# Causal scores in three fp32r passes over split queries and keys

### What is the reference?

```python
QKV = inputs @ Wqkv_w.T + Wqkv_b                       # inputs: 32 x 256 x 128
QKVh = QKV.reshape(b, s, 3, NHEAD, HEAD_DIM).transpose(0, 3, 2, 1, 4)
Q, K, V = (QKVh[:, :, 0], QKVh[:, :, 1], QKVh[:, :, 2])
scores = jnp.einsum('bhqd,bhkd->bhqk', Q, K) / math.sqrt(HEAD_DIM)
scores = scores + mask[None, None]                     # -inf for later keys
m = jnp.max(scores, axis=-1, keepdims=True)
z = jnp.exp(scores - m)
S = z / (jnp.sum(z, axis=-1, keepdims=True) + ghost.reshape(1, -1, 1, 1))
A = jnp.einsum('bhqk,bhkd->bhqd', S, V)
A = A.transpose(0, 2, 1, 3).reshape(b, s, NHEAD * HEAD_DIM)
return A @ Wo_w.T + Wo_b
```

### Which lines change?

Queries and keys are no longer evicted by DVE as fp32. ACT writes their rounded fp32r part (`q_hi`, `k_hi`, with the bias), DVE writes what is left (`q_lo`, `k_lo`), and TensorE takes three fp32r matmuls for each block of scores instead of one in fp32, the two heads by turns. The factor 1/8 of the scores moves into the weights and bias of the queries, scaled once on ACT ahead of the stage. On ACT the new step stands behind the exponentials of the pair before and ahead of the copy of the transposed probabilities; on DVE the rests stand where the eviction stood.

```diff
--- before.py
+++ after.py
@@ -1424,6 +1424,7 @@
         shifted, exp_ready = sem("shifted"), sem("exp_ready")
         shifted_x, normed = sem("shifted_x"), sem("normed")
         a_in, w_hi_ready, half_cleared = sem("a_in"), sem("w_hi_ready"), sem("half_cleared")
+        w_scaled = sem("w_scaled")
         chosen_ready, counted, routed = sem("chosen"), sem("counted"), sem("routed")
         route_set, listed = sem("route_set"), sem("listed")
         dve_step = sem("dve_step")
@@ -1483,6 +1484,9 @@
                             act.wait_ge(g_done, q - 1)
                         nc.scalar.activation(xT[:, q % 2, :], ps[:, q % 2, :], ACT.Copy).then_inc(xT_ready, 1)
                 act.wait_ge(a_in, 16 * 7)
+                nc.scalar.activation(a["bq"][:], a["bq"][:], ACT.Copy, scale=SCALE_A)
+                nc.scalar.activation(w[:, 0:QKV], w[:, 0:QKV], ACT.Copy, scale=SCALE_A).then_inc(w_scaled, 1)
+                act.wait_ge(w_scaled, 1)
                 nc.scalar.activation(a["w_hi"][:], w[:], ACT.Copy).then_inc(w_hi_ready, 1)
                 act.wait_ge(shifted, 1)
                 nc.scalar.activation(prob[:], prob[:], ACT.Exp).then_inc(exp_ready, 1)
@@ -1604,7 +1608,8 @@
             c[n] for n in ("w_hi", "w_lo", "wo", "bq", "bk", "bv", "bo", "ghost", "half_ident", "future_half"))
         slab = many(2, sb, "slab", [P, T], F32)
         slab_hi, slab_lo = many(2, sb, "slab_hi", [P, T], F32R), many(2, sb, "slab_lo", [P, T], F32R)
-        qT, kT = many(2, sb, "qT", [P, T], F32), many(2, sb, "kT", [P, T], F32)
+        q_hi, q_lo = many(2, sb, "q_hi", [P, T], F32R), many(2, sb, "q_lo", [P, T], F32R)
+        k_hi, k_lo = many(2, sb, "k_hi", [P, T], F32R), many(2, sb, "k_lo", [P, T], F32R)
         v = many(2, sb, "v", [P, 2, QKV], F32)
         nmax, sums = many(2, sb, "nmax", [P, 2, 2], F32), many(2, sb, "sums", [P, 2, 2], F32)
         total, rec = sb("total", [P, 2, 2], F32), many(2, sb, "rec", [P, 2, 2], F32)
@@ -1615,7 +1620,7 @@
 
         slab_in = many(2, sem, "slab_in")
         slab_hi_ready, slab_lo_ready = sem("slab_hi_ready"), sem("slab_lo_ready")
-        qk_done, qk_ready = sem("qk_done"), sem("qk_ready")
+        qk_done, qk_hi_ready, qk_ready = sem("qk_done"), sem("qk_hi_ready"), sem("qk_ready")
         v_done, v_ready = sem("v_done"), sem("v_ready")
         s_done, max_ready, exp_ready = sem("s_done"), sem("max_ready"), sem("exp_ready")
         totalled, rec_ready, divided = sem("totalled"), sem("rec_ready"), sem("divided")
@@ -1739,15 +1744,27 @@
                     wait(act, v_done, CHUNKS_V * (m - 1))
                     nc.scalar.activation(slab_hi[b][:], slab[b][:], ACT.Copy).then_inc(slab_hi_ready, 1)
 
+                def queries_keys_high(m, b, p):
+                    n = HP * m + p
+                    act.wait_ge(qk_done, n + 1)
+                    wait(act, s_done, n - 1)
+                    nc.scalar.activation(q_hi[p % 2][:], ps_q[:, 0:T], ACT.Identity, bias=bq[:, p:p + 1])
+                    nc.scalar.activation(k_hi[p % 2][:], ps_q[:, T:2 * T], ACT.Identity, bias=bk[:, p:p + 1])\
+                      .then_inc(qk_hi_ready, 1)
+
                 high_part(0, 0)
+                queries_keys_high(0, 0, 0)
 
                 def pair(m, b, p):
+                    after = (m, b, p + 1) if p + 1 < HP else (m + 1, 1 - b, 0)
                     taken = quad_at(*ago(m, b, p, 1))
                     if exists(taken[0]):
                         take(*taken)
                     before, turn = ago(m, b, p, 1), ago(m, b, p, TURN)
                     if exists(before[0]):
                         exps(*before)
+                    if exists(after[0]):
+                        queries_keys_high(*after)
                     if exists(turn[0]):
                         turned(*turn)
                     if p == 2 and exists(m + 1):
@@ -1759,11 +1776,11 @@
             def _(dve):
                 def queries_keys(m, b, p):
                     n = HP * m + p
-                    dve.wait_ge(qk_done, n + 1)
-                    wait(dve, s_done, n - 1)
-                    nc.vector.tensor_scalar(qT[p % 2][:], ps_q[:, 0:T], bq[:, p:p + 1], SCALE_A, ALU.add, ALU.mult)
-                    nc.vector.tensor_scalar(kT[p % 2][:], ps_q[:, T:2 * T], bk[:, p:p + 1], None, ALU.add)\
-                      .then_inc(qk_ready, 1)
+                    dve.wait_ge(qk_hi_ready, n + 1)
+                    nc.vector.scalar_tensor_tensor(q_lo[p % 2][:], ps_q[:, 0:T], bq[:, p:p + 1], q_hi[p % 2][:],
+                                                   ALU.add, ALU.subtract)
+                    nc.vector.scalar_tensor_tensor(k_lo[p % 2][:], ps_q[:, T:2 * T], bk[:, p:p + 1], k_hi[p % 2][:],
+                                                   ALU.add, ALU.subtract).then_inc(qk_ready, 1)
 
                 def values(m, b, n):
                     dve.wait_ge(v_done, CHUNKS_V * m + n + 1)
@@ -1855,9 +1872,10 @@
                     out = ps_s[p % 2]
                     heads = [slice(64 * h, 64 * h + 64) for h in range(2)]
                     for q in range(2):
-                        for h, rows in enumerate(heads):
-                            nc.tensor.matmul(out[:, h, q * P:(2 * q + 1) * P], qT[p % 2][rows, q * P:(q + 1) * P],
-                                             kT[p % 2][rows, 0:(q + 1) * P], start=True, stop=False)
+                        for i, (qs, ks) in enumerate(((q_hi, k_hi), (q_hi, k_lo), (q_lo, k_hi))):
+                            for h, rows in enumerate(heads):
+                                nc.tensor.matmul(out[:, h, q * P:(2 * q + 1) * P], qs[p % 2][rows, q * P:(q + 1) * P],
+                                                 ks[p % 2][rows, 0:(q + 1) * P], start=(i == 0), stop=False)
 
                         for a, n_keys in ((0, P), (1, P // 2)):
                             for h, rows in enumerate(heads):
```

### Where does the old version spend its time?

The page is one execution under the profiler, slowest core; times in us unless marked ns, Lnnn a source line. Parts: engine busy times, 40 slices in busy tenths (PEclk is TensorE's granted clock), DMA queues, the critical chain, the costliest instruction groups (busy, mean ns, idle before and its releaser), DMA issues. The chain is left out here.

```text
span 2672.4 us, 60749 instructions
## 1 busy us (share of the span) xinstructions
PE 2189.7 (82%) x19580; PEld 1687.8 (63%) x19580; DVE 1798.7 (67%) x4504; ACT 1244.1 (47%) x3751; POOL 1090.8 (41%) x1306
## 2 busy tenths in 40 slices
PE   3879522999999993469999999999999998899800
PEld 3479521455555552358888888888888886888800
DVE  6557473677777775677777777777777774555558
ACT  1124320466666662135555555555555554555510
POOL 1736522122222212146666666433333332555534
PEclk9989755699999997689999999999999998999955
DMA  6257544355555531110000000000000002676673
GB/s 134 69 169 245 171 140 41 38 57 56 55 56 55 55 35 59 47 36 22 20 20 20 20 19 20 10 4 4 4 4 4 4 1 86 206 209 207 208 218 106
DMA packets 176134, 196.03 MB, mean 73 GB/s; under 512 B 18096, under 2 KB 140080, under 8 KB 175664
## 3 DMA queue, kind: packets, MB, share of 16 engines
q1 hardware_dynamic: 162736, 167.48, 28.4%
q0 software_dynamic: 13312, 27.49, 2.9%
HBM read 120.46 MB, written 50.63 MB: 64 GB/s over the span
## 5 line engine op out<-in xcount | busy, mean ns | idle before, releaser
L1684 POOL TENSOR_TENSOR a_prob<-a_prob,a_rec 128x256 f32<-128x256 f32 (+1 forms) x512 | 411.7, 822 | 514.5 <-DVE a_rec L1792 514.5
L1719 ACT ACTIVATE a_prob<-a_ps_s,a_nmax 128x128 f32<-128x128 f32 (+1 forms) x1024 | 416.7, 423 | 230.3 <-DVE a_nmax L1780 230.3
L1187 DVE TENSOR_REDUCE f_nmax<-f_ps_s 128x2 f32<-128x512 f32 x512 | 338.7, 688 | 131.4 <-PE f_ps_s L1261 127.4
L1113 ACT ACTIVATE f_prob<-f_ps_t 128x512 f32<-128x512 f32 x512 | 299.7, 602 | 205.1 <-PE f_ps_t L1270 199.7
L1859 PE MATMUL a_ps_s<-a_kT,a_qT 64*128 64x128 f32 (+1 forms) x2048 | 279.9, 371 | 0.0
L1780 DVE TENSOR_REDUCE a_nmax<-a_ps_s 128x2 f32<-128x256 f32 (+1 forms) x512 | 259.9, 549 | 3.1 <-PE a_ps_s L1865 2.0
L653 POOL DMA_INDIRECT scratch_outs<-y,places x224 | 222.9, 995 | 85.9 <-issue 82.6
L1261 PE MATMUL f_ps_s<-f_ks,f_qs 65*128 65x256 bf16 x1024 | 208.4, 287 | 29.4 <-DVE f_nmax L1187 17.8
L1876 PE MATMUL a_ps_t<-ident,a_prob 128*128 128x128 f32 x1536 | 221.1, 280 | 3.4 <-ACT a_probT L1728 2.0
L1270 PE MATMUL f_ps_t<-f_qs,f_ks 68*128 68x256 bf16 x1024 | 203.0, 281 | 23.0 <-DMA f_qs<-f_mT 17.7
L783 PE MATMUL ps_y<-w,hid 128*128 128x128 f32 x1792 | 218.0, 275 | 0.0
(11 more groups left out here) (240 smaller groups left out, 4925.5 us busy)
## 6 DMA issues: line engine op xcount, KB each, us to landing
w<-in_w SPq DMA_DIRECT2D x112, 578.0 KB, 3.8
xr<-scratch_rows SPq DMA_DIRECT2D x112, 130.0 KB, 2.2
f_qs<-f_parts SPq DMA_DIRECT2D x192, 64.0 KB
f_ks<-f_parts SPq DMA_DIRECT2D x192, 64.0 KB
scratch_xnT<-xnT_b SPq DMA_DIRECT2D x16, 256.0 KB, 2.1
scratch_x_rows<-x SPq DMA_DIRECT2D x4, 1024.0 KB, 5.5
f_slab<-scratch_xnT SPq DMA_DIRECT2D x32, 128.0 KB, 2.1
scratch_x_rows<-row SPq DMA_DIRECT2D x4, 1024.0 KB, 5.1
```

The lines of the kernel that those rows point to most:

```text
L1113: nc.scalar.activation(prob[g % 2][:, k, :], ps_t[h % 2][:], ACT.Exp).then_inc(exp_done, 1)
L1187: nc.vector.tensor_reduce(nmax[j % 2][:, :, h], ps_s[h % 2][:].rearrange("p (r k) -> p r k", r=2), AX_X, ALU.max, negate=True).then_inc(ma ...
L1684: last = nc.gpsimd.tensor_tensor(cols, cols, over(rec[p % 2][:, q, :], (q + 1) * P, 2), ALU.mult)
L1719: last = nc.scalar.activation(prob[p % 4][:, h, cols], ps_s[p % 2][:, h, cols], ACT.Exp, bias=nmax[p % 2][:, q, h:h + 1], accum_out=sums[p ...
```

### How fast was the old version?

| | |
|---|---|
| time, median of 3 runs | 2667.41 us (2665.56 to 2727.72) |
| profiled execution | 2674.15 us, its span 2672.4 us |
| mean granted clock of TensorE | 0.911 |
| busy over the span: PE / DVE / ACT / POOL | 2189.7 / 1798.7 / 1244.1 / 1090.8 us |
| the same between 1900 and 2000 us, inside the causal stage | 100.00 / 73.55 / 56.73 / 38.42 us |
| score matmuls (L1859) | 279.9 us busy, 2048 records |
| eviction of queries (L1764) | 123.7 us busy, 256 times |

### Faster or slower?

The kernel now needs 8.8% more time.

The changed kernel takes 2914.46 us, median of 5 runs (2909.3 to 2962.31), against 2677.55 us of the kernel before in its 5 runs (2665.56 to 2727.72); the ratio is 1.0882, 95% interval 1.0837 to 1.0926. The profiled execution of the changed kernel was the slow one of the five (2962.31 us); its excess lies ahead of the causal stage, whose first row maxima came at 1211.2 us for 1162.1 before, with TensorE's granted clock at 0.81 for 0.86 up to there, so only the rows inside the stage are compared.

A forecast was written before the change was run, and what follows sets the result against it. TensorE bound the causal stage before, at 4.19 us a pair; a ring of ACT and DVE, about 5.05 us, would after. 2667 us plus 221 (220 ring, about 1 scaling weights) gave 2888, predicted as 2890 us, range 2825 to 2985.

The forecast's parts named there:

- a ring through ACT and DVE: Closed chain in the causal stage, passed once a pair: about 3.45 us before, about 5.05 after, setting the pace.
- The added passes: In each pair, two ACT passes by 478 ns, about 0.85 us together, and two DVE passes at 483 ns, about 0.90.
- The forecast +220 us: Causal stage: 0.86 us more a pair over 256 pairs, as the ring's length replaces TensorE's 4.19 us.
- TensorE's saving: Scores in the causal stage: slightly lighter matmuls, the saving lying in TensorE's new idle time, so nothing off the sum.
- its strongest way to a faster kernel: Ring stays under TensorE's time, cheaper passes save some 0.3 us a pair: 2590 us; faster by over 2% 0.04.
- A lower clock of TensorE when it idles: Upward risk: an idling TensorE may be granted a lower clock and join the ring; no size given.

### Why was the prediction right, and where it was off?

- **The main cause: a ring through ACT and DVE, closed by the order of two instruction lists.** The prediction had the new pace set by exponentials of pair p-1, rounded parts of pair p+1, rests, maxima of pair p, exponentials of pair p, each waiting for the one before, and TensorE idling beside it. It held in six of the eight pairs of a sequence; in the other two ACT also waited for TensorE's weighed values. The kernel went from 2677.55 to 2914.46 us (ratio 1.0882, 1.0837 to 1.0926), the causal stage from 1062.1 to 1300.7 us, TensorE in it from 100.00% to 88.03% busy. With no work changed and only ACT's step reordered (copy of the transposed probabilities, rounded parts, exponentials) it took 2721.0 us, 1.0145 (1.0072 to 1.0219) of before: the order was some 0.074 of the 0.0882, five sixths of the slowdown.
- **The size of the ring.** Forecast 5.05 us a pair, measured 5.10, and 5.03 without twelve steps in which TensorE's clock fell. The added passes, sized at 478 and 483 ns, took 483 and 488 ns on ACT, 484 and 475 ns on DVE. The forecast +220 us stands against +238.6 us in the stage, of which some 220 are the ring and some 19 the clock. With one DVE pass (0.40 us) of the ring left out the kernel took 2822.39 us, 92 us less: the step from pair to pair shrank by 0.39 or 0.40 us in six pairs of eight and hardly in the two in which ACT waited for TensorE's weighed values, and the twelve low-clock steps were gone as well. So the ring was sized well, but two pairs of eight have another limit too, and that the average came out within 0.02 us is in part luck.
- **TensorE's saving, forecast as hidden in its idle time.** That it can't be seen in the changed kernel is right: with two of the three passes taken out the kernel still took 2910.62 us.
- **The step that failed: the size of that saving.** The prediction said that the change lightens TensorE a little and priced it at 0.3 us a pair, 77 us, in its strongest way to a faster kernel. There is no saving: with the three passes alone, in the old order with TensorE full, the kernel took 2683.43 us, 1.0049 (1.002 to 1.0077) of before. The wide block shrinks by 0.08 us, the narrow one grows by 0.07. So even without a ring the change would have gained nothing, and the 2590 us forecast for that case were out of reach. The step was sized by three passes for four; but a pass started 0.11 us after the last over 128 columns and 0.12 us over 256, so over the narrow block three of them cost more than the one fp32 matmul.
- **A lower clock of TensorE when it idles** was named as an upward risk, and in a small way it came. In the stage the granted clock was 0.98 on average, for 1.00 before. It fell to 0.50 in twelve places, each in an output projection ahead of which TensorE had idled 1.8 to 1.9 us (it had idled 1.87 us ahead of another, too, in which the clock stayed). One such projection took 3.68 us instead of 2.05, the rounded parts waited for TensorE, and the step from pair to pair took 6.3 to 6.5 us instead of 4.9: some 19 us in all, an estimate from these steps.
- **What was not seen ahead.** A second ring lies under the first, of 4.18 us a pair plus some 2 us in the two pairs with an output projection, 4.60 on average, for 4.17 before: with the rounded parts moved ahead of the exponentials and the copy of the transposed probabilities left last, the kernel took 2794.08 us, not the 2675 expected. TensorE's transposes waited for the copy, the rounded parts for the projection behind those transposes, and the copy for the rounded parts and the exponentials.
- **Open.** With both rings cut the kernel is still 1.0145 of before, its stage 42.7 us longer. The three passes account for 4.0 us of that (1.0049 of the whole kernel's time). Some 27 us are new idle time of TensorE, nearly all of it a wait for a late eviction of an output (23.8 us in 1000 us of the stage); that is in the trace, but no run took it away. The last 12 us, more busy time of TensorE, have no cause shown.

### What carries over to other kernels?

When a change inserts a step on two engines, write down each engine's list in order and follow who waits for whom until the chain comes back to itself; add the lengths once round and compare with the busiest engine's time for the same unit of work. Here 3.5 us under 4.2 was free, and 5.1 us over 4.2 cost 8.8%, with every engine under 90% busy. Put a step whose input is ready early ahead of the long one that waits, and look for the next ring, since cutting one uncovers another. Look at a whole period of steps and not only at their average: two pairs of eight had another limit, and one sequence in three or so a step at the lower clock.

### What did the runs show of the hardware?

- A pass of two 64-row fp32r matmuls, one in each row half, started 0.11 us after the last with 128 columns and 0.12 us with 256: halving the columns saved next to nothing. Whether the loads of the stationary operand or the matmuls themselves set that pace wasn't tried.
- TensorE's granted clock fell from 1.00 to 0.50 for some 3 us in twelve of the 32 sequences of the changed kernel, each time behind 1.8 to 1.9 us of idle time (once such idle time, 1.87 us, was seen without a fall); in one of them 16 matmuls of 128 columns took 3.68 us instead of 2.05. In the kernel with one DVE pass less in the ring it fell in none of them.
- Leaving out two of the three passes of both blocks left the ratio where it was (1.0895 for 1.0882), and three of them in place of the fp32 matmul, in the old order, cost 1.0049: the same instructions were free or not by what else was waited for.
